# Attention in turns of two steps, GpSimd freed in the scan's input stage, and a reordered scan output stage

### Which function is being tuned?

```python
# 1: attention, 16 heads of 16, for each of 8 batches
h_tan = log_map0(h, curv)
q_hyp, k_hyp = exp_map0(heads(h_tan @ wq_w.T + wq_b), curv), exp_map0(heads(h_tan @ wk_w.T + wk_b), curv)
q_time = jnp.sqrt(1.0 / curv + jnp.sum(q_hyp * q_hyp, -1, keepdims=True))      # k_time alike
attn_logits = -(q_hyp . k_hyp - q_time * k_time) / math.sqrt(HD)
out = softmax(attn_logits) @ v_tan
x = layernorm(x + out @ wo_w.T + wo_b)
# 2: feed-forward with blockwise fp4 rounding (not touched)
# 3: selective scan, d_inner 512, d_state 16
x_in, z = split(x @ in_proj_w.T)
x_in = silu(conv4(x_in) + conv_b)
dt_raw, Bp, Cp = split(x_in @ x_proj_w.T)
dt = jnp.clip(softplus(dt_raw @ dt_proj_w.T + dt_proj_b), 1e-4, 10.0)
y = selective_scan(x_in, dt, A, Bp, Cp)
y = (layernorm(y) * ln_g + ln_b + D * x_in) * silu(z)
x = layernorm(x + y @ out_proj_w.T)
# 4: gated feed-forward with token shift (not touched)
```

### What does the change do?

In attention, a head goes by turns of two steps: row scores, both steps' turned scores, row scores, both steps' maxima subtracted, then the two output steps of the turn before; scores run 12 steps ahead instead of 14. GpSimd makes the three-fold broadcast copy of the queries' first part in the pack part, and its residual sum moves from the start of the batch to behind the second head's maxima. The squares of the next batch, which ScalarE did ahead of the output projection, are spread between its steps. In the scan's input stage GpSimd keeps only one clearing; its additions go to ScalarE, its subtractions to VectorE; the convolution writes straight into `u`; the rings go from 2 to 4 slots. In the scan's output stage the gated tiles are turned ahead of the z product, and the norm and store of a pair come one pair later, with two slots. Declarations of slots and semaphores are left out below.

```diff
-    LEAD = 14
+    LEAD = 12
...
             def splits(b):
                 split(b, 0, 0)
                 split(b, 1, 1)
+                nc.gpsimd.tensor_tensor(hbo[:], hb[:], bo_bc[:].unsqueeze(1).broadcast_to([P, TB, D]),
+                                        ALU.add).then_inc(s_hbo, 1)
...
+            def packed_first(b, t):
+                u, i = t % 2, b * TB + t
+                pool.wait_ge(s_p1, i + 1)
+                if t >= 2:
+                    pool.wait_ge(s_packT, 4 * (i - 1))
+                held()
+                nc.gpsimd.tensor_copy(pack[:, u, 0:H, 0:3, :],
+                                      part1[:, u, 0:H].unsqueeze(2).broadcast_to([P, H, 3, VEC])).then_inc(s_packp, 1)
...
                 pool.wait_ge(s_x1, b)
-                nc.gpsimd.tensor_tensor(hbo[:], hb[:], bo_bc[:].unsqueeze(1).broadcast_to([P, TB, D]),
-                                        ALU.add).then_inc(s_hbo, 1)
+                for t in range(TB):
+                    packed_first(b, t)
                 splits(b)
...
             def head(b, hd, par, left, first=False):
-                for c in range(TB):
-                    ahead, t = (c + LEAD) // TB, (c + LEAD) % TB
-                    if c == 1 and not first:
-                        outputs(b, hd - 1, TB - 1)
-                    if ahead <= left:
-                        row_scores(b, hd + ahead, t)
-                    logits(b, hd, par, c, first and c < 2)
-                    if c == 0 and not first:
-                        outputs(b, hd - 1, TB - 2)
-                    if c == 2 and not first:
-                        turned_back(b, hd - 1)
-                    if c >= 2:
-                        outputs(b, hd, c - 2)
-                    if c == 5 and left:
-                        row_turned(b, hd + 1, 1 - par)
+                for c in range(0, TB, 2):
+                    if c == 6 and left:
+                        row_turned(b, hd + 1, 1 - par)
+                    row_scores_ahead(b, hd, c, left)
+                    for n in (c, c + 1):
+                        turned_scores(b, hd, n, first and c == 0)
+                    if c == 2 and not first:
+                        turned_back(b, hd - 1)
+                    row_scores_ahead(b, hd, c + 1, left)
+                    for n in (c, c + 1):
+                        maxima_subtracted(b, hd, par, n)
+                    for n in (c - 2, c - 1):
+                        if c > 0:
+                            outputs(b, hd, n)
+                        elif not first:
+                            outputs(b, hd - 1, TB + n)
...
             def finish(b, more):
-                if more:
-                    squares(b + 1)
-                    log_roots(b + 1)
                 for t in range(TB):
...
                     nc.scalar.copy(attT[:, u].rearrange("p k t -> p (k t)"), ps_t[u][:, 0:D]).then_inc(s_attTs, 1)
+                    if more and t < QUAD:
+                        square(2 * t)
+                        square(2 * t + 1)
+                    if more and t == QUAD:
+                        log_roots(b + 1)
...
                 u, i = t % 2, b * TB + t
                 if t >= 2:
                     dve.wait_ge(s_packT, 4 * (i - 1))
-                nc.vector.tensor_copy(pack[:, u, 0:H, 0:3, :],
-                                      part1[:, u, 0:H].unsqueeze(2).broadcast_to([P, H, 3, VEC]))
...
# scan inputs: GpSimd, ScalarE, VectorE
-            with pool.Fori(0, B) as b:
-                for t in range(TB):
-                    pool.wait_ge(s_ex, b * TB + t + 1)
-                    nc.gpsimd.tensor_tensor(ex1[:, t], ex[:, t], one_col[:].broadcast_to([P, DI]),
-                                            ALU.add).then_inc(s_ex1, 1)
-                for t in range(TB):
-                    w, i = t % 2, b * TB + t
-                    pool.wait_ge(s_t1, i + 1)
-                    nc.gpsimd.tensor_tensor(dt[:, w], dt[:, w], pt[:, w, 0], ALU.subtract).then_inc(s_tr, 1)
-                    pool.wait_ge(s_u1, i + 1)
-                    nc.gpsimd.tensor_tensor(du[:, w], du[:, w], pu[:, w, 0], ALU.subtract).then_inc(s_ur, 1)
...
+                nc.scalar.activation(ex1[:, t], ex[:, t], ACT.Copy, bias=1.0).then_inc(s_ex1, 1)
...
+            def rests(b, t):
+                w, i = t % RING, b * TB + t
+                dve.wait_ge(s_t1, i + 1)
+                nc.vector.tensor_tensor(dt[:, w], dt[:, w], pt[:, w, 0], ALU.subtract).then_inc(s_tr, 1)
+                dve.wait_ge(s_u1, i + 1)
+                nc.vector.tensor_tensor(du[:, w], du[:, w], pu[:, w, 0], ALU.subtract).then_inc(s_ur, 1)
...
# scan output: TensorE, ScalarE, VectorE
             def step(p, w):
+                gated_turned(p - 1, 1 - w)
                 z_products(p)
                 x_turned(p + 1, 1 - w)
-                out_products(p - 1, 1 - w)
+                out_products(p - 1)
...
+                outs(p - 1)
                 gates(p, w)
                 xT_stored(p + 1)
-                outs(p - 1)
-                x_root(p - 1)
+                if not (early and p < 3):
+                    store(p - 3, 1 - w)
                 y_root(p + 1)
-                store(p - 1)
+                if not (early and p < 2):
+                    x_root(p - 2, w)
...
                 x_sums(p - 1, 1 - w)
-                x_norm(p - 1)
+                if not (isinstance(p, int) and p < 2):
+                    x_norm(p - 2, w)
```

More of the change, by code:

```diff
@@ L355, in row_turned, with logit_banks, turned_scores, maxima_subtracted @@
                 last.then_inc(s_mT, 1)
-            def logits(b, hd, par, c, first=False):
+            def logit_banks(c):
+                return [ps_s[c % 2][:, u * HALF:(u + 1) * HALF] for u in range(2)]
+            def turned_scores(b, hd, c, first=False):
+                if not first:
+                    pe.wait_ge(s_exp, b * TILES + hd * TB + c - 1)
+                for u, bank in enumerate(logit_banks(c)):
+                    nc.tensor.matmul(bank, qkT[0:KP, H + hd, c * P:(c + 1) * P],
+                                     qkT[0:KP, hd, u * HALF:(u + 1) * HALF], start=True, stop=False)
+            def maxima_subtracted(b, hd, par, c):
                 if c == 0:
                     pe.wait_ge(s_rows, b * H + hd + 1)
[L361 to L367, removed]
+                for u, bank in enumerate(logit_banks(c)):
                     row = slice(u * VW, (u + 1) * VW)
-                    nc.tensor.matmul(banks[u], ones[row, :], nrows[row, par, :], start=False, stop=True
+                    nc.tensor.matmul(bank, ones[row, :], nrows[row, par, :], start=False, stop=True
                                      ).then_inc(s_logit, 1)
@@ L500, in head @@
                     exps(b, hd, c)
-                    if c == 0 and not first:
+                    if c == 1 and not first:
                         outputs_stored(b, hd - 1)
@@ L533, in squares, with square @@
                 for t in range(TB):
-                    last = nc.scalar.activation(h_sq[:, t], hb[:, t], ACT.Square, accum_out=hn2[:, t:t + 1])
-                last.then_inc(s_hsq, 1)
+                    square(t)
+            def square(t):
+                nc.scalar.activation(h_sq[:, t], hb[:, t], ACT.Square, accum_out=hn2[:, t:t + 1]).then_inc(s_hsq, 1)
             def log_roots(b):
@@ L622, in finish @@
                     nc.scalar.copy(attT[:, u].rearrange("p k t -> p (k t)"), ps_t[u][:, 0:D]).then_inc(s_attTs, 1)
+                    if more and t == 0:
+                        act.wait_ge(s_h, b * 16 + 32)
+                    if more and t < QUAD:
[3 more added lines that the diff above has]
+                        log_roots(b + 1)
                 if not more:
@@ L671, in head @@
                         row_max(b, hd + ahead, (par + ahead) % 2, t)
-                    if c == 2 and left:
+                    if c == 3 and left:
                         joined(b, hd + 1, 1 - par)
@@ L893, in finish @@
                     nc.vector.tensor_tensor(hbo[:, t], ps_o[t % 2][:, 0:D], hbo[:, t], ALU.add).then_inc(s_y, 1)
+                    if more and t == QUAD - 1:
+                        log_series(b + 1)
+                    if more and t == QUAD + 2:
+                        log_arguments(b + 1)
                 dve.wait_ge(s_y, b * TB + TB)
@@ L1381, in ssm_input_phase @@
     NHALF = T // HALF
+    RING = 4
+    USES = TB // RING
     assert DI == HALF
@@ L1448, in ssm_input_phase @@
         s_stu = sem("u_saved")
-        s_stt = [sem(f"dt_parts_saved{w}") for w in range(2)]
-        s_std = [sem(f"du_parts_saved{w}") for w in range(2)]
+        s_stt = [sem(f"dt_parts_saved{w}") for w in range(RING)]
+        s_std = [sem(f"du_parts_saved{w}") for w in range(RING)]
         x_v = x2.rearrange("b (n p) d -> p b n d", p=P)
@@ L1668, in _ @@
             for t in range(TB):
-                split(B - 1, t)
+                first_parts(B - 1, t)
+                if t >= 1:
+                    second_parts(B - 1, t - 1)
```

(57 more changed lines are left out.)

112 lines of the change are left out of this document (65 added, 47 removed).

### Where does the old version spend its time?

One profiled execution on the slowest core, in us unless ns is written; L12 is line 12 of the kernel. 1 busy time (PEld: TensorE's weight loads), 2 busy tenths in 40 slices (PEclk: granted clock), 3 DMA queues, 4 the chain that ended last, 5 costly groups with the idle time before them and its releaser, 6 DMA issues. The chain is left out here.

```text
span 6371.1 us, 94620 instructions
## 1 busy us (share of the span) xinstructions
PE 5160.2 (81%) x27420; PEld 2063.8 (32%) x27420; DVE 4908.5 (77%) x10471; ACT 3773.4 (59%) x5329; POOL 1359.8 (21%) x1658
## 2 busy tenths in 40 slices
PE   6979889797979979796999854426888888877878
PEld 3333333333333333332566522211111111115555
DVE  6666575766667576665888688888999999987768
ACT  4555555555555555553444366666888888874434
POOL 0000000000000000000111134454444444434411
PEclk8989989898989989797999976665555555559999
DMA  0000000000000000000111123332111111124422
GB/s 24 1 14 1 14 1 1 14 1 14 1 14 1 1 14 1 8 1 27 35 41 43 49 88 117 120 117 73 50 49 50 49 50 49 51 68 149 150 91 73
DMA packets 198904, 273.56 MB, mean 43 GB/s; under 512 B 13989, under 2 KB 157989, under 8 KB 192454
## 3 DMA queue, kind: packets, MB, share of 16 engines
q1 hardware_dynamic: 181190, 252.90, 13.0%
q10 hardware_dynamic: 17408, 16.78, 0.8%
HBM read 151.14 MB, written 118.49 MB: 42 GB/s over the span
## 5 line engine op out<-in xcount | busy, mean ns | idle before, releaser
L644 DVE TENSOR_REDUCE at_nmax<-at_ps_t 128x1 f32<-128x512 f32 x2048 | 1320.8, 686 | 583.2 <-PE at_ps_t L344 565.8
L486 ACT ACTIVATE at_probsT<-at_ps_s 128x1024 f32<-128x1024 f32 x1024 | 1045.9, 1023 | 808.8 <-PE at_ps_s L369 808.8
L2044 DVE SCALAR_TENSOR_TENSOR sc_decayed<-sc_da,sc_state 128x256 f32<-128x256 f32 x2048 | 775.5, 424 | 9.3 <-ACT sc_da L1999 8.2
L2054 DVE CUSTOM_DVE_ANT_0 sc_state<-sc_xd,sc_decayed 128x256 f32<-128x256 f32 x2048 | 755.6, 408 | 0.0
L2006 ACT ACTIVATE sc_xd<-sc_ps_du,sc_bt 128x512 f32<-128x512 f32 x1024 | 649.9, 692 | 176.8 <-PE sc_ps_du L1947 176.8
L344 PE MATMUL at_ps_t<-at_qkT 108*128 108x512 bf16 x2048 | 711.0, 412 | 42.9 <-DVE at_nmax L644 19.5
L1912 POOL TENSOR_SCALAR sc_xd<-sc_xd 128x1024 f32<-128x1024 f32 x512 | 532.2, 1039 | 804.9 <-ACT sc_xd L2006 804.9
L1936 PE MATMUL sc_da<-sc_parts,sc_sel 24*128 24x512 bf16 x1024 | 566.0, 609 | 118.5 <-DMA sc_sel<-sc_sel 81.6
L1947 PE MATMUL sc_ps_du<-sc_parts,sc_sel 24*128 24x512 bf16 x1024 | 565.2, 609 | 112.5 <-ACT sc_xd L2006 112.5
L378 PE MATMUL at_ps_o<-at_probsT,at_v 128*32 128x256 f32 x8192 | 632.7, 392 | 1.2
L365 PE MATMUL at_ps_s<-at_qkT 108*128 108x512 bf16 x2048 | 623.6, 387 | 0.0
(11 more groups left out here) (308 smaller groups left out, 7990.8 us busy)
## 6 DMA issues: line engine op xcount, KB each, us to landing
dt_parts<-si_pt SPq DMA_DIRECT2D x64, 384.0 KB, 2.6
du_parts<-si_pu SPq DMA_DIRECT2D x64, 384.0 KB, 3.2
sc_parts<-dt_parts SPq DMA_DIRECT2D x128, 192.0 KB
sc_parts<-du_parts SPq DMA_DIRECT2D x128, 192.0 KB
u_tok<-si_ut SPq DMA_DIRECT2D x8, 2048.0 KB, 8.3
y<-sc_yo SPq DMA_DIRECT2D x256, 64.0 KB
so_yin<-y SPq DMA_DIRECT2D x32, 512.0 KB
so_uin<-u_tok SPq DMA_DIRECT2D x32, 512.0 KB
```

The lines of the kernel that those rows point to most:

```text
L486: nc.scalar.activation(probsT[:, c % RING, :], ps_s[c % 2][:], ACT.Exp).then_inc(s_exp, 1)
L644: nc.vector.tensor_reduce(nmax[:, par, c, t:t + 1], ps_t[c][:], AX_X, ALU.max, negate=True).then_inc(s_max, 1)
L2044: nc.vector.scalar_tensor_tensor(decayed[:, ch], da[q % 2][:, j % 2, ch], DECAY_MIN, state[:, (j - 1) % SRING, ch], ALU.max, ALU.mult).the ...
L2054: nc.vector._custom_dve(bass.dve_ops.TENSOR_ADD_SAT, out=state[:, j % SRING, ch], in0=xd[:, q % RING, j % 2, ch], in1=decayed[:, ch], s0=S ...
```

### How long did it take before?

| what | before |
|---|---|
| the profiled execution's own time | 6372.78 us (span 6371.1 us) |
| attention | about 0 to 2950 us |
| one head in its steady part | 15.60 us (599.76 to 615.36) |
| scan inputs | about 3655 to 4335 us |
| scan output | about 5690 to 6110 us |
| busy: PE / DVE / ACT / POOL | 81% / 77% / 59% / 21% |
| in 3650 to 4250 us: PE / DVE / ACT / POOL | 275.58 / 515.30 / 367.58 / 262.90 us of 600 |

### Faster or slower?

New time over old: 0.9654, so faster.

The kernel after takes 6158.55 us (median, 6156.37 to 6160.53) against 6379.23 us (6377.47 to 6382.16) for the kernel before: a ratio of 0.9654 [0.9637, 0.967], 3.5% faster. The forecast was 6185 us, 6105 to 6285.

What follows compares the result with a forecast made beforehand. TensorE was taken to bound attention, VectorE the scan inputs, a chain through ScalarE the scan output. 6381 - 85 - 10 - 30 - 10 - 30 - 40 = 6176, taken as 6185 us, range 6105 to 6285.

Steps and rivals of the forecast that it cites:

- Heads in turns of two: Attention: grouping steps by two takes a pair from 3.72 to 3.55 us, 0.7 us for each of 128 heads, 85 us.
- ScalarE's pair of exponentials: Attention: two exponentials in a row last 1.94 us, the second's bank is needed next turn; pair estimated 3.55, not 3.4 us.
- Twelve ahead instead of fourteen: Attention: twelve instead of fourteen scores ahead shorten the start of each batch, 10 us.
- The residual sum put off: Attention: VectorE's 4.50 us copy no longer stands behind GpSimd's sum; 4.3 us go in each of 7 batches, 30 us.
- Squares spread between the output projection's steps: Attention: squares that no longer stand before the projections give 10 us.
- Scan inputs: Scan's input stage, VectorE busy 86%: without GpSimd its instructions shorten, against added subtractions; net 30 us with shorter waits.
- the two slowed lines: Scan inputs: 64 VectorE subtractions of 1383 ns beside GpSimd (682 ns for a like one) and 64 like it save about 80 us.
- 128 added subtractions: Scan inputs: sixteen more VectorE subtractions a batch cost 128 x 0.7 = 90 us.
- shorter waits: Scan inputs: shorter waits are included in the stage's net gain of 30 us.
- Scan output: Scan's output stage: the turn ahead of the z products hides TensorE's 2.43 us wait for ScalarE's copy; 1.3 x 32 = 40 us.
- the limit that comes next: Scan output: VectorE limits once the copy is hidden, near 9.5 us a pair against about 11.2.

### Why was the prediction right in its sum and wrong in several steps?

The kernel became 221 us faster, to 6158.55 us; 6185 was forecast. The terms summed to 205 us and I took 196. The main cause is the new order of TensorE's work in the attention heads: with TensorE's work in a head put back to single steps, and nearly everything else as after, the kernel took 6257.18 us, 98 us of the 221. The others are a GpSimd sum that no longer stands beside VectorE's copy (31 us), GpSimd kept out of the scan's input stage (48), and the norm and store of a pair put off in the scan's output stage (41).

**Heads in turns of two: size right, source wrong.** I forecast 0.17 us in each of a head's four turns (two steps each), 85 us in all, from cheaper grouped matmuls. The head fell from 15.60 to 14.94 us, just that size. But three of the turns gained only 0.16 us together, and the fourth 0.50. In the three ordinary turns grouping does save about what I summed: 0.14 us in outputs, 0.07 to 0.20 in turned scores (0.86 to 0.99 for 1.06), 0.10 in subtractions (0.54 for 0.64). The second row score of a turn, at 0.74 to 0.79 us instead of 0.44, gives most of it back: its second weight load waits until VectorE has taken an earlier maximum (0.50 us idle, named by the trace). I had named only ScalarE's pair of exponentials as the remaining limit. It does hold the second pair of turned scores, whose weight load starts 0.05 us after the pair of exponentials ends (560.24 after 558.25 + 1.94), but in the three ordinary turns VectorE's wait comes later and ends last. The turn with 0.50 us is that of the head's transposition: a row score there no longer costs 0.71 us but 0.52, the transposition, now between full-size products instead of behind 32-row ones, 0.22 us of the line instead of 0.37, the subtractions 0.10 less and the turned scores 0.06 less. Its outputs already stood sixteen in a row before. Which placement does it was not split by a run. That the head met my number is luck.

**Twelve ahead instead of fourteen: 10 us forecast, about 10 found.** With twelve kept and single steps, a batch took 19.13 us from its first row score to its first exponential (mean of 8), before 21.83; from there to the last norm it took 247.06 us, before 245.68. That is 1.3 us in each of 8 batches, 10.5 in all. No run changed the lead alone, and with the turns of two the start takes 20.57.

**The residual sum put off: right.** Forecast 30 us; with the sum alone moved back, attention took 31.0 us longer in the profiles, and the kernel's median was 38.5 us higher. VectorE's 32-element copy takes 0.18 us alone and 4.51 beside GpSimd's sum of 4.83 us, with which it ends. The Trainium skill says in "SBUF — State Buffer", section "Who interferes with whom", that a VectorE copy in a 2-port mode and GpSimd share a port pair that whoever issues first holds for its whole instruction while the other blocks. The trace with the sum moved back agrees: the sum starts at 400.53 us and ends at 405.36, the copy starts at 400.91 and ends at 405.42. Behind the second head's maxima it does no such harm: the maxima that VectorE takes beside it last 678 to 693 ns, and their mean over all heads is 686.

**Squares spread between the output projection's steps: 10 us forecast, about nothing found.** I took them as standing ahead of the projection. Between batches that the loop repeats, TensorE isn't ready either: before, it sat 3.33 us and started the first transposition at 737.64 us, while the squares ran. After, with the squares out of the way, it sits 3.25 and 2.88 us with no releaser in the trace, and much the same at all six turns of the loop. From the last norm to the first copy of a transposition it is 6.2 us before (734.88 to 741.03) and 6.4 after (703.86 to 710.30). These lines show it, first before and then after.

```profile
737.64 1.11 PE L461 MATMUL at_ps_t<-identf,at_att 128*128 128x128 f32 x4 [3.33 <-issue]
```

```profile
706.53 0.47 PE L487 MATMUL at_ps_t<-identf,at_att 128*128 128x128 f32 x1 [3.25 <-issue]
...
709.89 0.80 PE L487 MATMUL at_ps_t<-identf,at_att 128*128 128x128 f32 x3 [2.88 <-issue]
```

Only between the first two batches, which no turn of the loop parts, is there a gain: from the last norm to the next batch's first projection matmul it is 12.02 us, before 16.13. At the six turns it is 19.43 us on the mean, before 18.85, so 4.1 us gained stand against 3.5 lost. I read the squares from the traces; no run gathered them again by themselves.

So attention gained 118 us where 135 was forecast. By the traces, from the first row score to the last norm it gained 99.8 us over the 8 batches (95 forecast for turns and lead), between the batches 24.2 (40 forecast for sum and squares), and in the pack part it lost 6.7 (0 forecast): that part went from 36.10 to 36.93 us on the mean, with GpSimd's broadcast copies of 0.90 to 1.20 us in it. No run put that copy back on VectorE, so its share stays open. Between the batches about 4 us went to projection matmuls at the lower clock, which the kernel before has at none of its batches.

**Scan inputs: right mechanism, one term mis-sized.** GpSimd's additions and subtractions slowed VectorE more than they relieved it. Forecast were 80 us on the two slowed lines, 30 on the convolution, 90 lost on 128 added subtractions, and 10 in shorter waits, a net 30 us. Measured were 84, 26, 87 and 2, and the stage fell by 48.3. What I left out is 23 us on instructions that I had not compared: the convolution's first term fell from 1123 to 810 ns (10.0 us), the clip from 520 to 417 (6.6 us), the third part's subtraction from 753 to 680 (4.7 us), and dt's argument from 771 to 746 (1.6 us). That it is GpSimd was tested by having it add idle tiles beside the kernel after: the kernel took 6313.17 us, the stage 148 us longer. The Trainium skill states in "SBUF — State Buffer", section "Who interferes with whom", that a VectorE instruction with two SBUF inputs contends with a GpSimd one that reads SBUF. The trace agrees: the same subtraction takes 681 ns alone and 1401 beside GpSimd. The doubled rings were not tested by a run, but the waits hold only 2 us.

**Scan output: right size, wrong step.** I forecast 40 us because turning the gated tiles ahead of the z products hides ScalarE's copy, for which TensorE waited 2.43 us a pair. The stage gained 48.6. But with TensorE's turn put back behind the z products it took 359.15 us instead of 358.43. With ScalarE's copies put back as well, TensorE waited 54.6 us in the stage for them and it still took 358.51. With the norm, root and store also back in the pair's own step, it took 399.69. So putting them off by a pair is enough alone for 41.2 us. The other 7.4 come from what was left then: the new order of loads, second slots for the residual sum and the output, and two steps taken out of the loop, which no run split. The deferral breaks a ring: VectorE's residual sum waited 64.9 us for the output product of the same pair, and ScalarE's next table load 51.3 us for VectorE's normalized output; after, 6.2 and 0. VectorE rose from 72% to 88% busy and limits. A part of that rise is not work: its normalized output now stands beside GpSimd's additions and takes 808 ns a tile instead of 453, 0.7 us a pair. The two moves do help where the norm is not deferred (372.24 us instead of 399.69), and add 0.1 us where it is: a second way to loosen the same ring, not a second gain. I named VectorE as the limit that comes next, but put the pair at 9.5 us; it is 10.64 and 10.27 in turn. The pair before was misread too: 11.2 us is the shorter of two that alternate, 12.47, 11.17, 12.75 and 11.07 us in four pairs from 5899.78, a mean of 11.9. The two errors cancel in part: 1.4 us a pair came, 1.3 had been forecast, and that is luck.

### What carries over to other kernels?

A wait that a change removes is no evidence of a gain until the row of the limiting engine moves too: here TensorE's wait for a copy could be given back, 54.6 us of it, at no cost. Where three engines hand one tile round within a step, first put off the part whose result nobody in the step needs. And price a helper engine by what it does to its neighbour's instructions, comparing every line of the stage and not only the worst two.

### What did the runs show of the hardware?

- GpSimd with data of its own and no consumer cost a stage of 639 us another 148 us through VectorE; 1024-wide two-input operations went from 1284 to 1602 ns, a TENSOR_SCALAR from 810 to 1363, and GpSimd's own additions took 2623 ns.
- Two stalls with no releaser stand on TensorE at each of the six turns of the batch loop, 3.25 to 3.70 and 2.30 to 3.03 us (706.53 and 709.89 us are the first). The first of them was there before too, 3.26 to 3.50 us, while ScalarE did its squares. What they are stays open.
- VectorE's normalized output of 128 x 256 took 416 ns with the norm in the pair's own step, and 808 with it one pair later, where the trace shows GpSimd's additions beside it.
- The same eight matmuls of the projection took 4.54 us after and 2.85 before, between the first two batches. The two timelines (after, then before):

```profile
392.80 4.54 PE L459 MATMUL at_ps_s<-at_wqkvT,at_hT 128*128 128x512 f32 x8 [2.25 <-ACT at_hT L608]
```

```profile
409.51 2.85 PE L434 MATMUL at_ps_s<-at_wqkvT,at_hT 128*128 128x512 f32 x8 [2.25 <-ACT at_hT L578]
```

The granted clock was 0.83 in 392 to 394 us and 0.50 in 394 to 396 after, the upper of the two levels (2.4 GHz) in part and then the lower (1.2 GHz), and 1.00 in 410 to 412 us before. TensorE had waited 2.25 us ahead of them in both, so that wait does not explain the difference, which stays open. It came back: by their starts, the last eight projection matmuls span 2.47 us at a granted clock of 1.00. With a stretch of 3.4 us at 0.50 in them they span 4.16, 3.49 and 3.68 us in three of the seven later batches after; with single steps in the heads such a stretch stands in all seven, and they span 3.48 to 4.16 us, and before in none. That is 3.9 us in the kernel after and 9.0 in the one with single steps, and a part of the 7 us by which unchanged attention code varied.
